# Second layer's expert blocks: result addresses computed earlier, register loads placed apart, and no GpSimd drain at two stage ends

## What was changed

Three things are changed. GpSimd no longer drains and no longer counts itself at the ends of the router and the blocks stages; it and the others wait for four counts instead of five there (`after`). VectorE computes the addresses of a unit's results (`destination`) right behind the low part of its transposed rows, two steps of the loop earlier, with one buffer for the intermediate values and six instead of three for the addresses; it waits for the stores of six units before, instead of three. TensorE reads the expert numbers of the first three units ahead of the loop, and those of unit i + 3 in the second product of unit i, one ahead of each block's matmuls, instead of both ahead of the first product of the unit itself.

```diff
         def end_of(eng, name):
             eng.drain().then_inc(phase_end, 1)
-            eng.wait_ge(phase_end, 5 * (PHASES.index(name) + 1))
+            after(eng, name)
+
+        def after(eng, name):
+
+            at = PHASES.index(name)
+            eng.wait_ge(phase_end, 5 * (at + 1) - max(0, at - 3))
...
                     send(g)
-                end_of(e, phase)
+                after(e, phase)
...
-                plane = [sb(st, n + f"plane{i}", [P, CB, TOP]) for i in range(YB)]
-                offset = [sb(st, n + f"offset{i}", [P, CB]) for i in range(YB)]
-                ids = [sb(st, n + f"ids{i}", [P, CB], I32) for i in range(YB)]
+                plane, offset = sb(st, n + "plane", [P, CB, TOP]), sb(st, n + "offset", [P, CB])
+                ids = [sb(st, n + f"ids{i}", [P, CB], I32) for i in range(2 * YB)]
...
+                def load_expert(b):
+                    expert[b] = e.value_load(expert_i[0:1, b:b + 1], min_val=0, max_val=E1 - 1)
+
                 def product(w, i, x2, k0, kb):
                     for j in range(CB):
                         o, b = w[:, j * D:(j + 1) * D], i * CB + j
+                        if kb == 1 and i + 3 < NU:
+                            load_expert((i + 3) * CB + j)
                         e.matmul(o, pick[:, b:b + 1].broadcast_to([P, P]), bias[:, kb, :], start=True, stop=False)
...
                 def hidden(i):
-                    for b in range(i * CB, (i + 1) * CB):
-                        expert[b] = e.value_load(expert_i[0:1, b:b + 1], min_val=0, max_val=E1 - 1)
                     if i >= 2:
...
+                for b in range(3 * CB):
+                    load_expert(b)
                 for s in range(-3, NU):
...
                 def destination(i):
-                    u, x = i % YB, xg[i % XG]
-                    if i >= YB:
-                        e.wait_ge(*b_stored[u](i - YB, CB - 1))
+                    x = xg[i % XG]
+                    if i > 0:
+                        e.wait_ge(*b_id(i - 1, CB + 1))
+                    if i >= 2 * YB:
+                        e.wait_ge(*b_stored[i % YB](i - 2 * YB, CB - 1))
...
                         low(xT, i, bank[i % 2]).then_inc(*b_xT_lo.inc(i))
+                        destination(i)
                     i = s + 1
                     if 0 <= i < NU:
                         e.wait_ge(*b_hT_hi(i))
                         low(hT, i, bank[4 + i % 2]).then_inc(*b_hT_lo.inc(i))
-                        destination(i)
...
-                            out=plane_d, out_offset=bass.IndirectOffsetOnAxis(ap=ids[i % YB][:, j:j + 1], axis=0),
+                            out=plane_d, out_offset=bass.IndirectOffsetOnAxis(ap=ids[i % (2 * YB)][:, j:j + 1], axis=0),
...
-                end_of(e, phase)
+                after(e, phase)
```

More of the change, by code:

```diff
@@ L2077, in destination @@
                 def destination(i):
-                    u, x = i % YB, xg[i % XG]
-                    if i >= YB:
-                        e.wait_ge(*b_stored[u](i - YB, CB - 1))
+                    x = xg[i % XG]
[3 more added lines that the diff above has]
+                        e.wait_ge(*b_stored[i % YB](i - 2 * YB, CB - 1))
                     for j in range(CB):
                         b = i * CB + j
-                        e.scalar_tensor_tensor(out=plane[u][:, j, :], in0=x[:, j, D:D + TOP],
+                        e.scalar_tensor_tensor(out=plane[:, j, :], in0=x[:, j, D:D + TOP],
                                                scalar=expert_f[:, b:b + 1], in1=planes[:], op0=ALU.is_equal,
@@ L2086, in destination @@
                     e.wait_ge(*b_id(i, CB - 1))
-                    e.tensor_reduce(offset[u][:], plane[u][:], AX_X, ALU.add).then_inc(*b_id.inc(i, CB))
+                    e.tensor_reduce(offset[:], plane[:], AX_X, ALU.add).then_inc(*b_id.inc(i, CB))
                     e.wait_ge(*b_id(i, CB))
-                    e.tensor_tensor(ids[u][:], offset[u][:], x[:, :, D + TOP], ALU.add).then_inc(*b_id.inc(i, CB + 1))
+                    e.tensor_tensor(ids[i % (2 * YB)][:], offset[:], x[:, :, D + TOP], ALU.add).then_inc(
+                        *b_id.inc(i, CB + 1))
                 for s in range(-3, NU):
```

## What the kernel has to compute

```python
shared = relu(xt @ sW1 + sb1) @ sW2 + sb2
probs = softmax(xt @ router_W + router_b)
top_p, top_i = top_k(probs, 3)
cw = zeros((n, 15)).at[arange(n)[:, None], top_i].set(top_p)
h = relu(einsum('nd,edh->neh', xt, eW1) + eb1)
ye = einsum('neh,ehd->ned', h, eW2) + eb2
routed = einsum('ned,ne->nd', ye, cw)
x = x + shared + routed
```

## Baseline

| | us |
|---|---|
| time, median of 3 runs | 1538.58 (1538.24 to 1541.24) |
| the profiled execution's own time | 1543.72 |
| span of the profile | 1541.9 |
| busy: TensorE matmul | 1173.2 (76%) |
| busy: VectorE | 844.3 (55%) |
| busy: GpSimd | 642.2 (42%) |
| busy: ScalarE | 547.8 (36%) |
| mean granted TensorE clock | 0.849 of full speed |

### Its profile

How to read it: one execution, slowest core, us unless ns; L and a number is a source line. 1 busy time by engine, 2 the same in 40 slices (tenths; PEclk the granted TensorE clock), 3 DMA queues, 4 the chain that set the end, 5 groups by cost and what they waited for, 6 DMA issues and landing times.

```text
span 1541.9 us, 23518 instructions
## 1 busy us (share of the span) xinstructions
PE 1173.2 (76%) x7424; PEld 1049.0 (68%) x7424; DVE 844.3 (55%) x2187; ACT 547.8 (36%) x979; POOL 642.2 (42%) x682
## 2 busy tenths in 40 slices
PE   5899996922689999995689999677645878888820
PEld 3688886921578888884468898666635778778820
DVE  6566633566466666542676651477762444544438
ACT  5343421300345555552433433345422232333300
POOL 7645223202136666645744410267771333333320
PEclk8899987555899999997699996767777999999965
DMA  6333321601034444435433331144452333333339
GB/s 193 79 77 70 80 45 34 226 0 61 18 82 98 98 98 98 103 45 118 115 85 74 75 72 26 35 130 137 141 164 59 89 101 92 96 94 91 96 126 316
DMA packets 116467, 147.92 MB, mean 96 GB/s; under 512 B 17793, under 2 KB 89643, under 8 KB 116286
## 3 DMA queue, kind: packets, MB, share of 16 engines
q1 hardware_dynamic: 88942, 99.12, 24.8%
q0 software_dynamic: 22176, 42.17, 11.2%
q10 hardware_dynamic: 5232, 5.13, 1.0%
HBM read 67.23 MB, written 50.30 MB: 76 GB/s over the span
## 4 chain that ended last, share of the span: by engine, by line
PE 60%; DVE 16%; DMA 7%; issue 6%; POOLq 3%; ACT 3%; POOL 2%; SPq 2%; another core or an unknown queue 0%; DVEq 0%; ACTq 0%
PE bank L98 9%; PE bank L99 8%; PE bank L100 8%; PE bank L342 7%; PE bank L2005 6%; DMA e_xg<-slots_scratch 3%; POOLq L163 3%; PE bank L346 3%; PE bank L280 3%; PE bank L1995 3%; PE bank L312 2%; DMA e_yc<-plane_scratch 2%; PE bank L943 2%; PE bank L306 2%; PE bank L2002 2%
## 5 line engine op out<-in xcount | busy, mean ns | idle before, releaser
L2113 POOL DMA_INDIRECT plane_scratch<-e_y,e_ids x110 | 108.4, 986 | 214.0 <-DVE e_y L2105 194.0
L565 DVE TENSOR_REDUCE a_nmax<-bank 128x4 f32<-128x308 f32 x256 | 118.3, 476 | 76.1 <-PE bank L280 69.8
L459 ACT ACTIVATE a_prob<-bank 128x512 f32<-128x512 f32 (+1 forms) x160 | 95.1, 601 | 180.3 <-PE bank L306 130.5
L342 PEld LDWEIGHTS bank<-a_vp,a_prob 128*128 128x128 f32 x1024 | 153.0, 206 | 5.1 <-ACT a_prob L459 0.7
L342 PE MATMUL bank<-a_vp,a_prob 128*128 128x34 f32 (+1 forms) x1024 | 145.1, 272 | 0.3 <-ACT a_prob L459 0.3
L1414 POOL DMA_INDIRECT e_xg<-xn_scratch,e_ids x64 | 74.1, 1157 | 126.1 <-DVE e_weight L1345 109.0
L1430 POOL DMA_INDIRECT acc_scratch<-e_y,e_ids x64 | 108.2, 1690 | 42.8 <-ACT e_y L1292 24.2
L1895 POOL DMA_INDIRECT slots_scratch<-e_recs,e_slot_i x96 | 104.9, 1092 | 34.7 <-issue 29.2
L98 PE MATMUL bank<-e_xs_hi,e_w_hi 128*128 128x512 f32 x256 | 106.4, 416 | 1.4 <-DVE e_xs_lo L1365 1.4
L2074 DVE TENSOR_TENSOR e_hT<-bank,e_hT 128x512 fp32r<-128x512 f32 x55 | 38.0, 692 | 126.1 <-ACT e_hT L2068 92.6
L280 PE MATMUL bank<-a_kblk,a_q_hi 128*128 128x308 f32 x256 | 94.2, 380 | 15.8 <-DVE a_nmax L565 15.2
(11 more groups left out here) (309 smaller groups left out, 3405.7 us busy)
## 6 DMA issues: line engine op xcount, KB each, us to landing
a_qaug<-a_q_hi SPq DMA_DIRECT2D x256, 64.0 KB, 2.0
e_xg<-slots_scratch SPq DMA_DIRECT2D x110, 130.0 KB
e_stage<-in_L_ffn_w SPq DMA_DIRECT2D x24, 512.0 KB, 3.8
e_yc<-plane_scratch SPq DMA_DIRECT2D x24, 512.0 KB, 8.9
a_qaug<-a_q_lo SPq DMA_DIRECT2D x128, 64.0 KB, 2.0
e_room<-in_L_ffn_eW SPq DMA_DIRECT2D x30, 256.0 KB
x_sb<-in_x SPq DMA_DIRECT2D x8, 512.0 KB, 7.9
a_qaug<-a_nmaxT SPq DMA_DIRECT2D x32, 128.0 KB
```

The lines of the kernel that those rows point to most:

```text
L342: e.matmul(o[:, 2 * VW * r:2 * VW * (r + wide)], x, vp[:, b, half, VAT[r]:VAT[r] + wide, :, :].rearrange("p r i n -> p (r i n)"), start=(r ...
L459: e.activation(prob[r, k % RING, :], bank[4 + k % 2][r, :], ACT.Exp, scale=float(DH) ** -0.5).then_inc(*a_prob.inc(L, k))
L565: e.tensor_reduce(nmax[:, j, h0:h0 + HC // 2], bank[2 + i % 2][:, 0:HC // 2 * KV].rearrange("p (h s) -> p h s", s=KV), AX_X, ALU.max, nega ...
L2113: e.indirect_dma_start(out=plane_d, out_offset=bass.IndirectOffsetOnAxis(ap=ids[i % YB][:, j:j + 1], axis=0), in_=y_sb[i % YB][:, j, :], i ...
```

## Forecast, written ahead of the run

The prediction took TensorE as the bound in the blocks, with both joints on the path that sets the end; 14 + 17 + 10 + 3 = 44 us saved from 1538.6 us gave 1494 us, between 1474 and 1512.

## On the chip

Run time went down by 5.4%.

The changed kernel takes 1459.04 us (median of 10 executions, 1442.69 to 1475.18) beside 1539.48 us before (10 executions, 1525.81 to 1557.7): a gain of 80 us. The ratio is 0.9458, 95% interval 0.9413 to 0.9503, which is 76 to 90 us; it leaves out the executions in which the kernel ran in a slower state.

What follows compares the result with a forecast made beforehand.

Steps and rivals of the forecast that it cites:

- The drains: At the joints before and behind the blocks: removing GpSimd's drain saves about 6.5 and 7.9 us, together 14 us.
- The waits for rows: In the blocks: addresses two steps earlier free buffers earlier, taking nearly all of TensorE's 19.2 us of waiting, 17 us.
- The issue gaps: In the blocks, ahead of a product's first matmul: of 28.1 us, a third, 10 us, is hidden by parting the register loads.
- The lower clock: In the blocks: fewer TensorE gaps spare some matmuls at the lower clock, 3 us.
- all loads hidden: In the blocks: upper case where no register load stalls TensorE, a gain of about 62 us, giving 1476 us.
- The strongest way to the other side: In the blocks: each parted load stalls TensorE 0.8 us in about 53 units, adding 42 us, 1550 us; chance of slower 0.03.

## Looking back

### Why the direction was right and the size half

The main cause of the measured gain, 1539.48 to 1459.04 us: TensorE's gaps in the blocks stage, of both kinds (waits for gathered rows, and the issue gaps ahead of a product's bias matmul), go when the rows come earlier. The stage falls from 304.7 to 233.7 us. With the addresses alone computed earlier it falls to 234.0 us, with nothing but six buffers of rows instead of four to 233.4 us; in both, the register loads stand as before. The other 14 us are GpSimd's two drains.

Point by point:

- **The drains: 14 us forecast, right.** The forecast took the time between the last store's traffic and the next fetch as lost, since SyncE waits for the stores themselves. In the traces the first joint shrank from 12.0 to 5.9 us and the one behind the blocks from 14.8 to 6.6; with only the drains taken away they measure 5.9 and 6.9 us. One reading beside the sum was off: the 11.63 us that the chain gives to GpSimd's queue behind the blocks, which the forecast called the drain's hold, also hold the last two stores; from the end of the last one (1479.51) to the fetch it was 9.1 us before, and 1.2 us after (1397.13 to 1398.32).
- **The waits for rows: 17 us forecast, right.** Before, TensorE waited 19.2 us for them behind the first joint, after 1.1 us.
- **The issue gaps: 10 of 28.1 us forecast; this step failed.** The forecast read them as a price that two register loads have in themselves, in whatever place of TensorE's instruction stream they stand, and credited a third for placing them apart. All 28.1 us went. With the addresses alone earlier and the pair of loads in its old place, the issue gaps were 0.4 us. The trace records the loads in TensorE's stream, which can run ahead of the matmuls. One pair in the kernel before, and one with six buffers (count, ns, first and last start in us), the latter with the matmuls that stand before and behind it in the stream:

```profile
L2018 PEldq TENSOR_LOAD <-e_expert_i x2: 299/316/333, 1379.0 to 1379.7; - x2
```

```profile
L2018 PEldq TENSOR_LOAD <-e_expert_i x2: 296/297/298, 1276.0 to 1276.6; - x2
```

```profile
1277.61 0.60 PE L1995 MATMUL bank<-ident,e_xg 128*128 128x128 f32 x4
1277.96 0.37 PE L2002 MATMUL bank<-e_bias,e_pick 128*128 128x256 f32 x1
```

  The matmuls around the first pair are shown below, from 1378.99 us. A pair with its checks takes the stream 1.2 to 1.5 us in both. What differs is how far ahead the stream is. With six buffers 49 of 54 pairs start 1.63 us ahead of the row transposes that stand before them, and the bias matmul follows the transposes' start by 0.35 us: the loads are hidden. In the kernel before, 34 of 54 pairs start at most 0.34 us ahead of the transposes, and there the bias matmul comes 1.19 to 1.66 us after the transposes' start; the 13 pairs that start over 1 us ahead cost nothing (0.35 to 0.36 us), the 7 between cost a part. By the trace's semaphore records the rows transposed just before those 34 pairs had landed at most 0.7 us ahead (with one exception), those before the 13 at least 1.19 us. So the stream stood waiting for the rows, its lead was gone, and the loads behind the wait lay open; the view put that under "issue", and not under the rows. The Trainium skill, "TensorE: Matmul & The Clock Gate", section "Architectural detail: the array is 16× 32×32, not 1× 128×128", gives TensorE a queue of 64 instructions; the runs agree that work ahead hides the loads, none shows how much is held.
- **What a gap costs beyond its shown idle time: not in the sum, about 12 us.** A matmul is shown as busy for longer than it holds up the next one, so a gap is counted from too late a point. The kernel before, one unit without gaps ahead of it and one with (start, us, ... idle before):

```profile
1376.05 0.60 PE L1995 MATMUL bank<-ident,e_h 128*128 128x128 f32 x4
1376.41 0.36 PE L2002 MATMUL bank<-e_bias,e_pick 128*128 128x256 f32 x1
...
1378.01 0.28 PE L2005 MATMUL bank<-e_w_lo,e_hT 128*128 x1
...
1378.99 0.63 PE L1995 MATMUL bank<-ident,e_xg 128*128 128x128 f32 x4 [0.70 <-DMA e_xg<-slots_scratch]
1380.43 0.36 PE L2002 MATMUL bank<-e_bias,e_pick 128*128 128x256 f32 x1 [0.82 <-issue]
```

  From transposes to bias matmul it is 0.36 us without a gap and 1.44 with one: 1.08 us for a gap shown as 0.82. From the last matmul of a product to the next transposes it is 0.98 us, where about 0.12 is the usual step: 0.86 for a gap shown as 0.70. By these two, 35 issue gaps cost 35 x 0.26 = 9 us more than they show, and 20 waits for rows 20 x 0.16 = 3 us.
- **The lower clock: 3 us forecast, about 6 measured.** Behind six of the waits for rows (1.0 to 2.1 us long), product matmuls started 0.21 us apart instead of 0.117 (the 1.2 instead of the 2.4 GHz level; granted clock 0.76 from 1184 to 1191 us, 1.00 from 1372 to 1376). There were 71 such steps before and 10 after: 61 x 0.095 = 6 us. The granted clock of the stage rose from 0.95 to 0.99.
- **The sum put right**, from start to start over all 55 units, before less after: the bias matmuls behind row transposes came 38.0 us earlier in all, the row transposes behind products 22.7 us, and the steps inside products and transposes were 10.4 us shorter, 6 of them by the clock. That is the stage's 71.0 us, and with 14.3 us of the joints the 85.3 us of the traces. The forecast's 10 us for the loads stand against 38.0, its 17 for the rows against 22.7, its 3 for the clock, which it gave without a working, against the 6. Even its end for all loads hidden (1476 us) was too slow, because it took each gap at its shown length.
- **The strongest way to the other side** (each parted load stalls as long as the pair did, 1550 us) did not come: with only the loads placed apart the issue gaps were 0.2 us, and the stage took 264.5 us.

What the moved loads are worth in the whole change is settled only in part. Beside early addresses, with the drains in place, the profiled execution shows them worth nothing in the stage (234.0 against 233.7 us). With the drains gone and the loads put back, the stage took 247.6 us, and 246.6 us with six buffers of rows as well: from about the fifteenth unit on, units ran in turns of about 4.3 and 4.7 us. In these turns rows lay ready 8 us and more ahead, yet in every second unit the loads started only 0.5 to 0.7 us ahead of the transposes and lay partly open: of the 14 us that the stage with four buffers is longer, 10 stand between row transposes and bias matmul. So there the moved loads guard some 13 us. In the other units ScalarE waited about 4 us, for a count of TensorE's product that came 2.3 to 2.6 us after the end shown for its last matmul. In the whole change one unit of 4.35 us stands at about the place where the turns began, and the next run at 4.17 again. Why that count comes late, what starts the turns, and whether they need the drains gone, no trace here shows. Each of these stage lengths is one execution: by the whole times, early addresses alone reached a ratio of 0.9626 (0.9592 to 0.966) against 0.9458, 26 us apart (at least 14 by the two intervals) with the drains worth 14, so the moved loads may be worth something there too.

### What to carry to other kernels

A gap in front of a register load or any other small serial item is a symptom to be asked about: if the instruction stream has just waited for data, making the data earlier may remove both, and more buffers are the quickest way to try it (here two more gave 71 us in the stage). Look up when the item itself ran, and how far ahead of the engine. Price a gap from start to start against an undisturbed repeat of the same instructions, not by its shown idle time. Parts of a change that remove the same wait do not add, so measure each alone before crediting it: here 70.7 and 40.2 us alone were 71.0 us together.

### What the runs showed of the hardware that was not expected

- A pair of register loads took TensorE's instruction stream 1.2 to 1.5 us, and cost nothing where it started 1.63 us ahead of the transposes before it.
- GpSimd's drain released the others 9.1 us after the end of its last store instruction, and about 8 us after that store's traffic; waiting for the last store's own signal instead took 1.2 us. All four kernels with the drain behind the blocks show 9.1, all four without it 1.2.
- The blocks stage has a steady way of running in pairs of units (about 9.0 us for two instead of 8.35), which once begun stayed almost to the end in both kernels that showed it; two more buffers did not break it.
- Matmul rows overlap: four transposes are shown as 0.60 us long while the next instruction starts 0.36 us after them. The Trainium skill, "Perfetto Trace Analysis", section "Tensor Engine Instruction (MATMUL, LD_WEIGHTS)", says that TensorE's end times are computed and not observed; the trace agrees, and starts are the ones to measure by.
